# Transposing quantised weights by DMA instead of on TensorE in an adaLN block

**Trace summary.** One profiled execution on the slowest core, in us unless ns is written; L12 is line 12 of the kernel. 1 busy time (PEld: TensorE's weight loads), 2 busy tenths in 40 slices (PEclk: granted clock), 3 DMA queues, 4 the chain that ended last, 5 costly groups with the idle time before them and its releaser, 6 DMA issues.

```text
span 115.6 us, 2247 instructions
## 1 busy us (share of the span) xinstructions
PE 107.8 (93%) x708; PEld 94.0 (81%) x708; DVE 95.5 (83%) x250; ACT 77.4 (67%) x192; POOL 55.0 (48%) x73
## 2 busy tenths in 40 slices
PE   0599999999999998999999999999999999999980
PEld 0598897878888996989998878787788779999970
DVE  0394899999998999999989999989999868368541
ACT  1401669998699975798699888786997899400000
POOL 6060607009359821897075646934634196934000
PEclk9999999999999999999999999999999999999999
DMA  3899968920130000000000000000000200002222
GB/s 118 291 292 402 410 237 268 297 57 0 24 69 0 6 0 0 0 6 0 3 0 0 3 0 6 0 3 1 0 0 0 91 6 0 0 0 91 99 91 91
DMA packets 5288, 8.55 MB, mean 74 GB/s; under 512 B 1430, under 2 KB 2716, under 8 KB 5276
## 3 DMA queue, kind: packets, MB, share of 16 engines
q1 hardware_dynamic: 4992, 7.87, 20.5%
q10 hardware_dynamic: 284, 0.53, 1.4%
HBM read 7.35 MB, written 1.05 MB: 73 GB/s over the span
## 4 chain that ended last, share of the span: by engine, by line
PE 57%; DVE 1%; issue 0%
PE bank L1411 26%; PE bank L1431 13%; PE bank L1353 11%; PE bank L1399 3%; PE bank L1252 2%; PE bank L1379 2%; PE bank L1420 1%; DVE y L1014 0%; DVE x L1019 0%; PE bank L1273 0%; DVE mv L938 0%
## 5 line engine op out<-in xcount | busy, mean ns | idle before, releaser
L1411 PE MATMUL bank<-hhi,wguT 128*128 128x512 f32 x64 | 26.1, 407 | 0.0
L442 POOL TENSOR_TENSOR acc<-acc,sq 128x512 f32<-128x512 f32 x14 | 18.4, 1316 | 14.8 <-ACT sq L622 14.4
L1411 PE MATMUL bank<-hlo,wguT 128*128 128x512 f32 x64 | 25.2, 394 | 0.0
L436 POOL TENSOR_TENSOR hlo<-h,hhi 128x512 fp32r<-128x512 f32 x6 | 7.6, 1286 | 17.3 <-ACT hhi L530 10.1
L1431 PE MATMUL bank<-wprT,ghi 128*128 128x256 f32 x64 | 15.5, 284 | 0.0
L1431 PE MATMUL bank<-wprT,glo 128*128 128x256 f32 x64 | 15.4, 283 | 0.0
L1411 PEld LDWEIGHTS bank<-hhi,wguT 128*128 128x128 f32 x64 | 12.0, 188 | 3.1 <-ACT sg L610 0.4
L1411 PEld LDWEIGHTS bank<-hlo,wguT 128*128 128x128 f32 x64 | 12.1, 188 | 2.3
L993 DVE TENSOR_TENSOR bank<-bank,sg 128x512 f32<-128x512 f32 x16 | 11.0, 690 | 1.9 <-ACT sg L610 1.6
L1431 PEld LDWEIGHTS bank<-wprT,glo 128*128 128x128 f32 x64 | 12.3, 192 | 0.0
L1431 PEld LDWEIGHTS bank<-wprT,ghi 128*128 128x128 f32 x64 | 12.3, 192 | 0.0
(11 more groups left out here) (138 smaller groups left out, 282.3 us busy)
## 6 DMA issues: line engine op xcount, KB each, us to landing
raw<-in_L_ffn_w_gate_up SPq DMA_DIRECT2D x4, 512.0 KB, 7.9
x<-in_L_attn_hidden_states SPq DMA_DIRECT2D x4, 256.0 KB, 4.8
raw<-in_L_ffn_w_proj SPq DMA_DIRECT2D x2, 512.0 KB, 5.1
out<-x SPq DMA_DIRECT2D x4, 256.0 KB, 2.0
wqkv<-in_L_attn_w_qkv SPq DMA_DIRECT2D x3, 256.0 KB, 5.9
wmod<-in_L_wmod SPq DMA_DIRECT2D x1, 768.0 KB, 7.4
wmod<-in_L_wmod ACTq DMA_DIRECT2D x1, 512.0 KB, 5.7
wmod<-in_L_wmod SPq DMA_DIRECT2D x1, 256.0 KB, 6.2
```

What stands on the lines that cost most here:

```text
L436: pool.tensor_tensor(hlo[:, dc, use % B, :], h32[:, dc, :], hhi[:, dc, use % B, :].bitcast(F32), ALU.subtract).then_inc(s_lo[use], 1)
L442: pool.tensor_tensor(acc[:, b, :], acc[:, b, :], sq[:, u % NSQ, :], ALU.add).then_inc(s_acc, 1)
L1411: ins = pe.matmul(ps[:, :], wguT[:, c + (0 if name == "gate" else PR_CHUNKS), dc, t, :], half[:, dc, b, :], start=(dc == 0 and h == 0), st ...
```

**Timings so far.**

| what | value |
|---|---|
| time, median of 3 runs | 116.35 us (116.34 to 116.46) |
| the profiled execution's own time / its span | 117.4 / 115.6 us |
| TensorE busy | 107.8 us (93%) |
| VectorE busy | 95.5 us (83%) |
| ScalarE busy | 77.4 us (67%) |
| GpSimd busy | 55.0 us (48%) |
| granted TensorE clock | full speed over the whole span |
| matmuls of the gate row (L1319), 128x512 f32 x2 | 1.1 us busy, from 17.6 us on |
| scaled identities (L842) x4, VectorE | 0.87 us busy, at 16.3 us |

**Task.**

```python
mod = (_silu(c) @ wmod).reshape(B, 6, 1, -1)          # sa, ca, ga, sb, cb, gb
ga = (2 * (ga >= 0) - 1) * jnp.maximum(jnp.abs(ga), 0.25)   # gb likewise
h = _layernorm(x) * (1 + ca) + sa
x = x + ga * attention(h, w_qkv, b_qkv, w_out, b_out)  # one head of 256
h = _layernorm(x) * (1 + cb) + sb
x = x + gb * ffn(h, w_gate_up, w_proj)

def ffn(x, w_gate_up, w_proj):                         # hidden size 1024
    gate, up = jnp.split(x @ ternary_quant(w_gate_up).T, 2, axis=-1)
    hn = rms_norm(_silu(gate) * up)
    return hn @ ternary_quant(w_proj).T

def ternary_quant(w_fp32, g=64):
    w = w_fp32.astype(bfloat16)
    w_g = w.reshape(-1, g)
    scale = clip(mean(abs(w_g), axis=-1, keepdims=True), 1e-08, None)
    w_hat = (clip(round(w_g / scale), -1, 1) * scale).reshape(w.shape)
    return w + (w_hat - w)
```

**Modification.** The transposes of the quantised weights are made by a DMA from `diff` to a new SBUF tile `wTb` (two buffers), issued by SyncE; ScalarE copies from there. TensorE's `w_t`, its PSUM uses and the bf16 identity go. The attention gate's row is copied by VectorE to `gac`, stored to an HBM scratch row and read back spread over the partitions. The loads of the gate and up weights have rows of 1 KB in place of 4 KB. The last store is split in two. The orders of all engines, the bank assignment and the order of the loads are new.

```diff
+        gac = sb("gac", [P, B, DC])
+        wTb = sb("wTb", [P, 2, CH // P, P], BF16)
-        identb = sb("identb", [P, P], BF16)
-        diag = sb("diag", [P, 4, P], scope=attention)
...
-            gu_v = wgu_d.rearrange("(c p t) d -> c p (t d)", p=P, t=CT)
+            gu_v = wgu_d.rearrange("(c t p) d -> c p t d", p=P, t=CT)
...
+            def transpose_w(k):
+                sp.wait_ge(s_diff, k + 1)
+                if k >= 2:
+                    sp.wait_ge(s_wT, 2 * (k - 2) + 2)
+                sp.dma_start_transpose(wTb[:, k % 2, :, :], diff[:, k % NDIFF, :]).then_inc(d_wT[k], 16)
+            def spread_attention_gate():
+                broadcast(gac, s_gac, ga_d, d_gas, gaB, d_ga)
...
             load_x(0, 0)
             load_x(0, 1)
+            load_modulation(1)
             load_query_key()
             load_x(1, 0)
-            load_modulation(1)
             load_out()
             load_x(1, 1)
+            load_w(0)
             load_value()
-            load_w(0)
             load_w(1)
             load_w(2)
             load_w(3)
+            load_modulation(2)
+            spread_attention_gate()
             load_w(4)
-            load_modulation(2)
             load_w(5)
             spread_bias()
+            transpose_w(0)
...
+            transpose_w(5)
             spread_gate()
-            store(0)
-            store(2)
-            store(4)
-            store(6)
+            store(0, 2)
+            store(2, 2)
+            store(4, 2)
+            store(6, 1)
+            store(7, 1)
...
@@ ScalarE: w_t, and part of its order @@
-                ps = written(act, "wT", k, half)
+                act.wait_ge(d_wT[k], 16)
...
-                    dst = wguT[:, c, half, :, :].rearrange("p t h -> p (t h)")
-                    ins = act.activation(dst, ps[:, :], ACT.Copy)
+                    src = wTb[:, k % 2, half:CH // P:2, :]
+                    ins = act.activation(wguT[:, c, half, :, :], src, ACT.Copy)
...
+            spread_scales(1)
+            cast(4)
             input_hi(1, 1)
             magnitudes(3, 0)
             exponentials(0)
+            v_hi(0)
             exponentials(1)
+            cast(5)
+            exponentials(2)
...
@@ VectorE @@
-            def diagonals():
-                for b in range(B):
-                    for oc in range(DC):
-                        last = dve.tensor_scalar(diag[:, b * DC + oc, :], ident[:, :], modc[:, GA, oc, b:b + 1],
-                                                 None, ALU.mult)
-                last.then_inc(s_diag, 1)
+            def attention_gate_row():
+                dve.tensor_copy(gac[:, :, :].rearrange("p b o -> p o b"), modc[:, GA, :, :]).then_inc(s_gac, 1)
...
                 if n == 0:
-                    dve.wait_ge(s_B, 1)
+                    dve.wait_ge(d_ga, 16)
...
@@ TensorE @@
-            def w_t(k, half):
...
-                    ins = pe.matmul(dst, diff[:, k % NDIFF, cols_t], identb[:, :], start=True, stop=True)
-                done(ins, "wT", k, half)
```

More of the change, by code:

```diff
@@ L68 @@
 _ORDER = [
-    ("cols", 1), ("modA", 2), ("zT", 0, 0, 5), ("modAT", 1), ("A", 0, 4), ("A", 1, 6), ("modG", 7), ("woT", 2),
[15 rows of a table removed]
+    ("cols", 5), ("modA", 3), ("modAT", 7), ("modG", 4), ("zT", 0, 0, 7), ("modGT", 5), ("zT", 0, 1, 0),
[7 rows of a table added]
+    ("gate", 3, 1), ("up", 3, 7), ("gate", 4, 4), ("up", 4, 0), ("gate", 5, 1), ("up", 5, 3), ("gate", 6, 2),
[5 rows of a table added]
 ]
@@ L229, in build @@
         s_vecs = sem("s_vecs")
-        s_diag = sem("s_diag")
-        s_B = sem("s_B")
+        s_gac = sem("s_gac")
+        d_gas = sem("d_gas")
+        d_ga = sem("d_ga")
         s_inv = sem("s_inv")
@@ L265, in build @@
         s_wT = sem("s_wT")
+        d_wT = [sem(f"d_wT{k}") for k in range(NCH)]
         s_sg = sem("s_sg")
@@ L296, in reader_done @@
                     "modAT": (s_mod, 1), "modGT": (s_mod, 2), "modBT": (s_mod, 3),
-                    "woT": (s_woT, 1), "uk": (s_uk, 1), "vecs": (s_vecs, 1), "M": (s_M, 1),
-                    "gaB": (s_B, 1)}[name]
+                    "woT": (s_woT, 1), "uk": (s_uk, 1), "vecs": (s_vecs, 1), "M": (s_M, 1)}[name]
         def added(u):
@@ L351, in spread_bias, with store @@
                 broadcast(gcb, s_gcb, gcb_d, d_gcbs, gcbB, d_gcb)
+            def spread_attention_gate():
+                broadcast(gac, s_gac, ga_d, d_gas, gaB, d_ga)
             def spread_gate():
                 broadcast(gbc, s_gbc, gb_d, d_gbs, gbB, d_gb)
-            def store(n):
-                sp.wait_ge(s_out, n + 2)
+            def store(n, count):
+                sp.wait_ge(s_out, n + count)
                 b, i = n // TB, n % TB
-                sp.dma_start(out_v[b, :, i * D:(i + 2) * D],
-                             x[:, n:n + 2, :].rearrange("p i d -> p (i d)")).then_inc(d_out, 16)
+                sp.dma_start(out_v[b, :, i * D:(i + count) * D],
+                             x[:, n:n + count, :].rearrange("p i d -> p (i d)")).then_inc(d_out, 16)
             load_x(0, 0)
             load_x(0, 1)
+            load_modulation(1)
             load_query_key()
             load_x(1, 0)
-            load_modulation(1)
             load_out()
             load_x(1, 1)
+            load_w(0)
             load_value()
-            load_w(0)
             load_w(1)
@@ L403, in link @@
                 pool.wait_ge(s_pool, chain[0])
-            pool.wait_ge(s_const, 3)
+            pool.wait_ge(s_pool, 2)
+            pool.wait_ge(s_const, 2)
             def rstd_of(h):
@@ L454, in _ @@
             values_lo(1)
+            values_lo(2)
             add_bias(0)
-            values_lo(2)
             values_lo(3)
+            values_lo(4)
             add_bias(1)
             add_bias(2)
-            values_lo(4)
             add_bias(3)
             values_lo(5)
+            values_lo(6)
             inverse_deviation2(0)
             add_bias(4)
-            add_bias(5)
-            values_lo(6)
             inverse_deviation2(1)
             values_lo(7)
+            add_bias(5)
             add_bias(6)
@@ L475, in _ @@
             add_bias(7)
+            accumulate(1)
             inverse_deviation2(5)
-            accumulate(1)
+            accumulate(2)
             inverse_deviation2(6)
-            accumulate(2)
             inverse_deviation2(7)
@@ L638, in _ @@
             cast(0)
+            cast(1)
             value_weights_hi()
-            cast(1)
             cast(2)
+            input_chunk("zT", 1, 0)
             spread_scales(0)
-            gate_rows()
             t_hi(0, 0)
-            spread_scales(1)
+            input_hi(1, 0)
             t_hi(0, 1)
             cast(3)
-            input_chunk("zT", 1, 0)
             input_chunk("zT", 1, 1)
-            v_hi(0)
-            input_hi(1, 0)
+            spread_scales(1)
+            cast(4)
             input_hi(1, 1)
@@ L654, in _ @@
             exponentials(0)
+            v_hi(0)
             exponentials(1)
+            cast(5)
+            exponentials(2)
             v_hi(1)
+            v_hi(2)
+            v_hi(3)
+            prob_t(0)
             t_hi(1, 0)
-            v_hi(2)
-            cast(4)
-            v_hi(3)
-            spread_scales(2)
[L662 to L669, removed]
+            prob_t(1)
+            magnitudes(3, 1)
+            exponentials(3)
+            v_hi(4)
+            t_hi(1, 1)
+            prob_t(2)
+            spread_scales(2)
             v_hi(5)
-            exponentials(3)
-            magnitudes(4, 0)
+            spread_scales(3)
             v_hi(6)
+            v_hi(7)
+            w_t(0, 0)
             prob_t(3)
             exponentials(4)
-            spread_scales(3)
+            magnitudes(4, 0)
             prob_t(4)
+            magnitudes(4, 1)
+            w_t(0, 1)
             exponentials(5)
-            v_hi(7)
-            w_t(0, 0)
-            magnitudes(4, 1)
+            exponentials(6)
             prob_t(5)
-            exponentials(6)
-            w_t(0, 1)
             input_chunk("z2T", 0, 0)
             prob_t(6)
+            input_hi(2, 0)
             input_chunk("z2T", 0, 1)
-            input_hi(2, 0)
+            w_t(1, 0)
             input_hi(2, 1)
             exponentials(7)
-            w_t(1, 0)
             w_t(1, 1)
+            silu(0)
+            spread_scales(4)
             prob_t(7)
-            w_t(2, 0)
-            silu(0)
             silu(1)
             square(0)
+            product_hi(0)
+            w_t(2, 0)
             w_t(2, 1)
-            product_hi(0)
-            spread_scales(4)
+            square(1)
             silu(2)
-            square(1)
             w_t(3, 0)
@@ L705, in _ @@
             w_t(3, 1)
+            square(2)
             silu(3)
-            square(2)
             product_hi(2)
             silu(4)
+            spread_scales(5)
+            silu(5)
             square(3)
-            silu(5)
```

(297 more changed lines are left out.)

62 lines of the change are left out of this document (20 added, 42 removed), and 27 rows, old and new, of the table _ORDER.

**Effect.** New time over old: 1.034, so slower.

The changed kernel took 120.61 us (median of 4 runs, 119.68 to 123.41) against 116.34 us (116.33 to 116.46): 1.034 times the time before, 95% interval 1.026 to 1.042. One run of the four, the one of 123.41 us, was disturbed and is not in the ratio. The profiled execution took 121.16 us, with a span of 119.4 us.

The account below looks back on a forecast made before the run. The prediction took TensorE, busy from 12 us to the end of the output products, as the bound. Its terms summed as 116.35 - 4.2 + 2.2 = 114.3 us; it predicted 114.2 us, range 112.4 to 117.6 us.

Parts of the forecast that it names:

- 2.9 us for the transposes: On TensorE, twelve groups of four transposing matmuls, 0.24 us each, go; the prediction put this at about 3.0 us.
- TensorE is the limit, so matmuls taken away shorten the kernel: TensorE, busy from 12 us to the output products' end: matmuls removed shorten the kernel by their length, if fed in time.
- VectorE, with almost no idle time: Ahead of 84 us VectorE is almost never idle and loses only 0.9 us of work; 1 us of saving returns as waits.
- The gate row lands near 26 us, the fifth chunk near 30 us: Attention gate row ready at about 13 us, back near 26 us; fifth weight chunk, issued at about 22 us, lands near 30 us.
- Those waits cost 1 us of TensorE: Gate row at the first value block and fifth chunk's cast ahead of the first exponentials: 1 us of TensorE waiting.
- the term for what is given back: Whole kernel: 2.2 us added back in the sum, with 1 us estimated from VectorE and 1 us from TensorE waiting.
- The rival, each transpose over 8 us: ScalarE stands at copies of chunks two to four, about 2 us at three places: 118.5 us; slower by over 0.2% had 0.22.
- The last store halved, 0.2 us: At the kernel's end, halving the last store may give 0.2 us.

**Why the prediction was wrong.**

The forecast was 114.2 us, the kernel took 120.61 us. The main cause of the loss is the attention gate row's trip through HBM. With the transposes and the new orders kept and the feed-forward gate row sent early, the kernel took 115.98 us with the attention row on TensorE and 122.52 us with it through HBM. In the kernel before, that row's trip alone brought 125.37 us against 116.91 us. The transposes by DMA are not what made the change slower: in the kernel before they alone, with the feed-forward gate row kept out of their way, took 117.76 us against 117.39 us. (The forecast's terms add up to 114.3 us, or 114.2 us with 2.9 us for the transposes; nothing hangs on the difference.)

- **TensorE is the limit, so matmuls taken away shorten the kernel.** It held where the engines could use it. From the first gate to the first output product the time fell from 34.9 to 33.2 us, which is the six transposing groups of that stretch at 0.24 us and little more. It did not hold as a rule: with the old orders, and the feed-forward row's store ahead of the fifth transpose, the output products started at 95.7 us without the matmuls and at 95.8 us with them. The forecast gave VectorE, with almost no idle time, as the reason why part of the saving comes back. That is possible and not shown: in that kernel the fifth transpose, issued beside the scattered store, kept ScalarE standing for 2.56 us and TensorE behind it for 1.36 us, so part of the saving went there.
- **The gate row lands near 26 us, the fifth chunk near 30 us.** The row landed at 29.1 us: it was ready at 14.8 us in place of 13, the store took 9.5 us in place of 8.6 and the read 4.8 in place of 3.9. The chunk's cast waited 2.05 us and began at 30.35 us, as forecast.
- **Those waits cost 1 us of TensorE. This is the step that failed**, the term for what is given back. The forecast followed the row to the value blocks and the chunk to its cast, where TensorE stood 0.53 us behind the value blocks, and stopped there. It did not ask what else stands behind the row's store in SyncE's order. The bias row does: issued at 25.7 us, landed at 42.4 us. GpSimd stood 3.55 us at its addition, the low half of the fourth value block stood behind that, and TensorE stopped for 2.25 us ahead of the first context product. In the kernel before, the bias row landed at 33.6 us and held nothing on TensorE. The first gate product came 5.8 us late with about 2.5 us of matmuls fewer ahead of it (six groups of 0.24 us and the gate row's 1.1 us), so about 8 us were lost where 2.2 were forecast. With the attention row back on TensorE and the feed-forward row early it came at 61.4 us, with the row's own 1.0 us of matmuls ahead of it again. Between these two profiled executions about 6 of the 8 us go with the attention row, and some 2 are left for the rest, the new orders above all.
- **The start was not in the forecast.** In the profiled execution of the changed kernel TensorE was through the products ahead of the gate row's place at 20.5 us, where the kernel before was through the same ones at 17.6 us. The first matmuls ran slowly for longer: the second group of modulation products, eight of them, took 1.07 us in place of 0.63 us. Why is not shown. These 2.9 us cannot be simply added to the row's cost or taken from it, as the row landed at 29.1 to 29.6 us in slow and quick starts alike: with the bias row's store released at once, the profiled execution was through the same products at 17.7 us, and its first gate product still came at 65.5 us. So the gate products came late also where the start was quick.
- **A hole costs more than its length.** Behind that hole TensorE was granted 0.50 of its clock, 1.2 GHz in place of 2.4, from 46 to 49 us. Three us at half speed do 1.5 us of work, and the two executions with a mean granted clock of 1.00 were 1.1 and 1.5 us shorter. The Trainium skill, "TensorE: Matmul & The Clock Gate", section "What's actually happening", says that activity releases the throttle and that an idle array falls back to 1.2 GHz; the trace agrees in kind, with 1.00 while TensorE stood, 0.50 from 46 us on and 1.00 again from 50 us on, though the fall came when TensorE had been back at work since 44.35 us. The forecast had no term for this.
- **The feed-forward gate row was not in the forecast at all.** Its store stood behind the last transpose and landed in SBUF at 107.4 us; VectorE waited 2.5 us for it. In the profiled execution no banks ran out by then, and the output products took 16.0 us as before, so in the full change it cost little. It would have been the next limit: with the attention row back on TensorE alone the kernel took 118.74 us against 116.91 us, with a hole of 1.06 us there and the clock at 0.50 from 107 to 110 us. With the transposes alone it made a hole of 3.98 us and a time of 122.74 us against 116.91 us.
- **The rival, each transpose over 8 us, was false.** They landed in 2.8 us at the median. The Trainium skill, "VectorE: DVE Perf Modes", section "The three transpose paths", gives 1309 ns for one 128x128 block by DMA; the six here, of eight such blocks each, took 2.8 us at the median and 5.2 us at most, so it would be too dear to multiply that figure by the blocks. The forecast was right in kind that a late landing makes ScalarE and TensorE stand, and named the wrong transfer. One transpose was about that slow, beside a scattered store: with the transposes alone in the old orders and that store ahead of the fifth, its copies began 9.3 us after its issue.
- **The last store halved, 0.2 us.** From the last matmul's start to the span's end it fell from 3.8 to 3.5 us.

What stays open: how the attention row's loss divides between its own late landing and the bias row held behind it. The kernel that released the bias row's store at once took between 120.51 and 128.61 us and does not tell. Why moving the feed-forward row early, with the attention row still through HBM, made the kernel slower (1.046 against 1.034 times the time before, in different stretches of runs) was not traced to one cause; its first gate product came at 68.4 us in place of 66.7. How long the first matmuls run slowly in executions that were not profiled is not known, so the split of the 8 us rests on one execution of each kernel, while the times of 115.98 and 122.52 us rest on several.

**What to carry to other kernels.**

When a row or a chunk is moved to a DMA, follow the issuing engine's whole list, not only the new transfer: whatever stands behind a wait for a store is late by it, and so is what other in-order engines keep behind that. Here a row of 2 KB, scattered by elements and read back, took 14.3 us, while a matmul of 1.1 us made the same row; such a trip belongs in a stretch where nothing waits for it, as the feed-forward gate row's did when it was sent right after the row was made (115.98 us against 116.68 us, with the attention row on TensorE). Work taken from the busiest engine is not worth its length by itself: the same transposes by DMA gave nothing in the old orders (117.76 us against 117.39 us), and 0.7% of the time with new orders and both gate rows out of the way, where 2.5% had been taken from TensorE.

**What the runs showed of the hardware.**

- A store of 2 KB in single elements from 128 partitions to HBM took 7.8 to 12.7 us: 8.2 us with no other transfer under way, 12.7 us right behind two loads of 512 KB, 9.1 and 11.5 us right behind a transpose; the load of 256 KB that brings it back spread over the partitions took 3.0 to 5.7 us. The Trainium skill, "DMA: Bandwidth & Descriptors", section "Rules for kernel authors", says that a strided last dimension becomes one descriptor per element; that goes with the times here, while the output stores of 256 KB in whole rows landed in 2.0 us.
- A DMA transpose of 128x1024 bf16 from SBUF to SBUF took SyncE 1.23 us to issue in most cases (3.4 us at the most) and landed in 2.8 to 3.1 us at the median of each kernel. Issued 5 us behind such a scattered store, it landed in 6.4 us; issued 2.4 us behind one, its data was waited for until 9.3 us after the issue.
- Holes of TensorE of 2.25, 3.98 and 4.80 us were each followed by a stretch at a granted clock of 0.50 (from 46 to 49, 109 to 112 and 30 to 36 us), and so was one of 1.06 us (from 107 to 110 us). A hole of 1.45 us ahead of the output products, with the attention row on TensorE and the feed-forward row's store ahead of the last transpose, was followed by 1.00 throughout.
- The first matmuls of a kernel ran slowly for different lengths of time: 16 modulation products and the eight behind them took 1.08 and 1.07 us in the changed kernel, 1.08 and 0.63 us in the kernel before, and 0.65 and 0.63 us with the attention row on TensorE and the feed-forward row early. The page's clock row shows full speed there in all three.
